# Threshold guesses moved from GpSimd to VectorE, with the sign passes reordered over the batches

### What does this kernel compute?

```python
# x: (4, 256, 256), ctx: (4, 256, 64): 4 batches of 256 rows, 8 tiles of 128 rows
sim = jnp.einsum('bhnd,bhmd->bnm', Q, K) / (jnp.sqrt(jnp.float32(d)) * H)
k = max(1, int(n * TOP_K_RATIO))                    # 76 of 256
threshold = jax.lax.top_k(sim, k)[0][:, :, -1:]     # the 76th largest of each row
sparse_mask = (sim >= threshold).astype(sim.dtype)
A_learned = jax.nn.sigmoid(sim) * sparse_mask
A_learned = (A_learned + jnp.swapaxes(A_learned, -1, -2)) * 0.5
x = x + (1.0 - gamma) * _layernorm(x) + gamma * A_learned
...
x = x + moe(_layernorm(x))                          # 8 experts, 2 for each token, F = 688
```

### Which lines change?

GpSimd keeps one operation for each batch, the deviation. VectorE makes the first guess from it and both corrections, in operations over the two tiles of a batch at once; the factors become constants. The passes on ScalarE go in another order, and the copy of a batch's similarities to SBUF comes behind its last pass, not ahead of it. The statistics of x are cut in three pieces (2, 1 and 5 tiles) that stand between other work of VectorE.

```diff
+AHEAD = tuple((N / 2 - TARGET) / density for density in GUESS_DENSITY)
+PER_SIGN = tuple(-0.5 / density for density in GUESS_DENSITY)
...
-        passes = [(0, 0), (0, 1), (1, 0), (2, 0), (1, 1), (3, 0), (2, 1), (3, 1)]
+        passes = [(0, 0), (1, 0), (0, 1), (2, 0), (3, 0), (1, 1), (2, 1), (3, 1)]
...
             for b, i in passes:
-                if i == STEPS_OF_GUESS - 1:
-                    copy_sim(b)
-                act.wait_ge(guess_ready[b], TPB * (i + 1))
+                act.wait_ge(guess_ready[b], i + 1)
                 for r in range(TPB):
...
+                if i == STEPS_OF_GUESS - 1:
+                    copy_sim(b)
...
+            def first_guess(b):
+
+                t = slice(b * TPB, (b + 1) * TPB)
+                dve.wait_ge(deviation_ready, b + 1)
+                nc.vector.scalar_tensor_tensor(guess[:, t], deviation[:, t], GUESS_AT, mvs[:, t, 0], ALU.mult, ALU.add)\
+                  .then_inc(guess_ready[b], 1)
+                nc.vector.scalar_tensor_tensor(guess_base[:, t], deviation[:, t], GUESS_AT + AHEAD[0], mvs[:, t, 0],
+                                               ALU.mult, ALU.add).then_inc(dve_step, 1)
+                steps[0] += 1
+
+            def next_guess(b, i):
+
+                t = slice(b * TPB, (b + 1) * TPB)
+                dve.wait_ge(signs_counted, TPB * (passes.index((b, i)) + 1))
+                step(nc.vector.tensor_tensor(steepness[:, t], signs[:, t], deviation[:, t], ALU.mult))
+                nc.vector.scalar_tensor_tensor(guess[:, t], steepness[:, t], PER_SIGN[i], guess_base[:, t], ALU.mult,
+                                               ALU.add).then_inc(guess_ready[b], 1)
+                if i < STEPS_OF_GUESS - 1:
+                    dve.wait_ge(guess_ready[b], i + 2)
+                    nc.vector.scalar_tensor_tensor(guess_base[:, t], deviation[:, t], AHEAD[i + 1], guess[:, t],
+                                                   ALU.mult, ALU.add).then_inc(dve_step, 1)
+                    steps[0] += 1
...
-            for b in range(B):
-                sim_statistics(b)
-                if b == 0:
-                    projected(3)
+            sim_statistics(0)
+            projected(3)
+            sim_statistics(1)
+            first_guess(0)
+            sim_statistics(2)
+            first_guess(1)
+            next_guess(0, 0)
+            sim_statistics(3)
+            first_guess(2)
+            x_statistics(0, 2)
+            next_guess(1, 0)
+            first_guess(3)
+            x_statistics(2, 3)
+            next_guess(0, 1)
             dve.wait_ge(const_ready, 1)
             find_threshold(0)
+            next_guess(2, 0)
+            next_guess(3, 0)
+            next_guess(1, 1)
             find_threshold(1)
-            x_statistics()
+            x_statistics(3, NT)
+            x_aggregates()
+            next_guess(2, 1)
             find_threshold(2)
             nc.vector.sem_inc(searched, 1)
+            next_guess(3, 1)
             find_threshold(3)
...
-            guess_slopes(0)
-            next_guess(0, 0)
-            guess_slopes(1)
-            next_guess(0, 1)
-            guess_slopes(2)
-            next_guess(1, 0)
-            guess_slopes(3)
-            next_guess(2, 0)
-            next_guess(1, 1)
-            next_guess(3, 0)
-            next_guess(2, 1)
-            next_guess(3, 1)
+            for b in range(B):
+                t = slice(b * TPB, (b + 1) * TPB)
+                pool.wait_ge(sim_stats, TPB * (b + 1))
+                nc.gpsimd.tensor_tensor(deviation[:, t], mvs[:, t, 1], half[:, t], ALU.pow).then_inc(deviation_ready, 1)
```

More of the change, by code:

```diff
@@ L138, in xattn_moe_kernel @@
         half = sb("half", [P, NT], F32)
-        factors = sb("factors", [P, 2, STEPS_OF_GUESS], F32)
-        slopes = sb("slopes", [P, 2, STEPS_OF_GUESS, NT], F32)
+        steepness = sb("steepness", [P, NT], F32)
         signs = sb("signs", [P, NT], F32)
@@ L266, in xattn_moe_kernel @@
         sim_stats, searched = sem("sim_stats"), sem("searched")
+        deviation_ready = sem("deviation_ready")
         guess_ready = [sem(f"guess_ready{b}") for b in range(B)]
@@ L650, in _ @@
             act.wait_ge(signs_counted, TPB * len(passes))
+            act.wait_ge(sim_copied, B)
             for b in range(B):
@@ L795, in sim_statistics, with x_statistics, x_aggregates @@
                     nc.vector.bn_aggr(mvs[:, b * TPB + r, :], stats_sim[:, b * TPB + r, :]).then_inc(sim_stats, 1)
-            def x_statistics():
+            def x_statistics(first, end):
                 dve.wait_ge(x_loaded, 16)
-                for j in range(NT):
+                for j in range(first, end):
                     nc.vector.bn_stats(stats[:, j, :], xs[:, j, :]).then_inc(dve_step, 1)
-                steps[0] += NT
+                steps[0] += end - first
+            def x_aggregates():
                 dve.wait_ge(dve_step, steps[0])
@@ L822, in find_threshold @@
                 t = b * TPB
-                dve.wait_ge(guess_ready[b], TPB * (STEPS_OF_GUESS + 1))
+                dve.wait_ge(guess_ready[b], STEPS_OF_GUESS + 1)
                 dve.wait_ge(sim_copied, b + 1)
@@ L1160, in _ @@
             nc.gpsimd.memset(half[:], 0.5).then_inc(const_step, 1)
[L1161 to L1164, removed]
+            pool.wait_ge(const_step, 4)
             nc.gpsimd.affine_select(out=ident[:], in_=ones_f[:], compare_op=ALU.is_equal, fill=0.0, base=0,
@@ L1180, in _ @@
             nc.gpsimd.iota(lim[:], pattern=[[P, MAXT]], base=0, channel_multiplier=0, **imprecise).then_inc(const_step, 1)
-            pool.wait_ge(const_step, 17)
+            pool.wait_ge(const_step, 13)
             step(nc.gpsimd.tensor_scalar(lim[:, 2:3], lim[:, 2:3], 1.0, float(CAP_REST), ALU.mult, ALU.add))
             pool.sem_inc(const_ready, 1)
-            def guess_slopes(b):
+            for b in range(B):
                 t = slice(b * TPB, (b + 1) * TPB)
-                bc = [P, 2, STEPS_OF_GUESS, TPB]
@@ L1188, in guess_slopes @@
                 pool.wait_ge(sim_stats, TPB * (b + 1))
[L1189 to L1211, removed]
```

### What does the profiler show before the change?

How to read it: one execution, slowest core, us unless ns; L and a number is a source line. 1 busy time by engine, 2 the same in 40 slices (tenths; PEclk the granted TensorE clock), 3 DMA queues, 4 the chain that set the end, 5 groups by cost and what they waited for, 6 DMA issues and landing times.

```text
span 197.3 us, 3369 instructions
## 1 busy us (share of the span) xinstructions
PE 160.3 (81%) x1155; PEld 154.6 (78%) x1155; DVE 143.5 (73%) x392; ACT 106.7 (54%) x227; POOL 95.1 (48%) x136
## 2 busy tenths in 40 slices
PE   5940001999847999999999999999999999999930
PEld 5830001999837889999999999999999999999920
DVE  5557399988987498859859859849949949955410
ACT  2055898404550158487487487477477477544100
POOL 8278825005343770005835835835844844526260
PEclk9995555699965899999999999999999999999995
DMA  3899200003342249387388388379488321305040
GB/s 85 271 370 358 81 3 0 0 5 106 110 143 83 84 119 316 109 245 218 39 263 262 39 248 270 39 246 278 50 254 265 42 62 11 44 0 57 0 56 0
DMA packets 18499, 25.82 MB, mean 131 GB/s; under 512 B 6832, under 2 KB 12464, under 8 KB 18480
## 3 DMA queue, kind: packets, MB, share of 16 engines
q1 hardware_dynamic: 14464, 20.38, 30.4%
q0 software_dynamic: 3856, 5.06, 15.4%
q10 hardware_dynamic: 160, 0.15, 0.3%
HBM read 21.35 MB, written 4.49 MB: 131 GB/s over the span
## 4 chain that ended last, share of the span: by engine, by line
PE 68%; DVE 13%; POOL 7%; issue 5%; DMA 3%; ACT 1%; ACTq 0%; POOLq 0%; DVEq 0%
PE ps L550 17%; PE ps L509 12%; PE ps L515 12%; PE ps L510 11%; PE ps L376 4%; PE ps L499 3%; PE ps L560 2%; POOL out L1262 2%; DMA ctx_sb<-in_ctxT 1%; PE ps L380 1%; PE ps L421 1%; DVE stats L801 1%; DMA xg<-xn_rows,gather_ids 1%; PE ps L424 1%; POOL deviation L1189 1%
## 5 line engine op out<-in xcount | busy, mean ns | idle before, releaser
L1262 POOL DMA_INDIRECT out<-y,scatter_ids x24 | 39.5, 1645 | 55.2 <-DVE y L1062 50.1
L509 PE MATMUL ps<-xt_hi,w_hi 128*128 128x288 f32 (+1 forms) x176 | 50.3, 301 | 0.1
L510 PE MATMUL ps<-xt_hi,w_lo 128*128 128x288 f32 (+1 forms) x176 | 49.3, 295 | 0.0
L293 DVE TENSOR_TENSOR w_lo<-raw,w_hi 128x688 fp32r<-128x688 f32 (+2 forms) x48 | 39.9, 850 | 0.2
L515 PE MATMUL ps<-xt_lo,w_hi 128*128 128x288 f32 (+1 forms) x176 | 38.1, 298 | 0.0
L376 PE MATMUL ps<-ones_f 128*128 128x128 f32 x84 | 16.3, 368 | 22.8 <-DVEq L971 21.7
L1252 POOL DMA_INDIRECT xg<-xn_rows,gather_ids x24 | 27.7, 1156 | 12.8 <-issue 7.0
L509 PEld LDWEIGHTS ps<-xt_hi,w_hi 128*128 128x128 f32 (+1 forms) x176 | 32.6, 185 | 0.5 <-DVE att L1032 0.4
L376 PEld LDWEIGHTS ps<-ones_f 128*128 128x128 f32 x84 | 15.0, 274 | 22.9 <-DVEq L971 21.8
L510 PEld LDWEIGHTS ps<-xt_hi,w_lo 128*128 128x128 f32 (+1 forms) x176 | 32.8, 187 | 0.0
L716 ACT CAST w_hi<-raw 128x688 fp32r<-128x688 f32 (+1 forms) x42 | 32.5, 791 | 0.2
(11 more groups left out here) (158 smaller groups left out, 263.1 us busy)
## 6 DMA issues: line engine op xcount, KB each, us to landing
raw<-in_down SPq DMA_DIRECT2D x8, 640.0 KB
raw<-in_gate SPq DMA_DIRECT2D x8, 624.0 KB
raw<-in_up SPq DMA_DIRECT2D x8, 624.0 KB
xn_rows<-xn SPq DMA_DIRECT2D x2, 528.0 KB, 3.0
xs<-in_x SPq DMA_DIRECT2D x1, 1024.0 KB, 7.0
raw<-in_down_rest SPq DMA_DIRECT2D x16, 48.0 KB
raw<-in_gate SPq DMA_DIRECT2D x8, 64.0 KB
raw<-in_up SPq DMA_DIRECT2D x8, 64.0 KB
```

What stands on the lines that cost most here:

```text
L293: return ns.tensor_tensor(w_lo[slot][:, c0:c1], raw[slot][:, c0:c1], w_hi[slot][:, c0:c1].bitcast(F32), ALU.subtract)
L509: nc.tensor.matmul(out, w_hi[s][:, c:c + width], xt_hi[:, k, :], start=(k == 0), stop=False)
L510: nc.tensor.matmul(out, w_lo[s][:, c:c + width], xt_hi[:, k, :], start=False, stop=False)
L1262: pool.indirect_dma_start(out=out_rows, in_=y[e % 2][t][:], in_offset=None, out_offset=bass.IndirectOffsetOnAxis(ap=scatter_ids[0:rows, c: ...
```

### How fast was the old version?

| | before |
|---|---|
| median of 3 runs | 199.7 us (199.6 to 199.94) |
| the profiled execution's own time | 199.0 us |
| its span in the profile | 197.3 us |
| granted TensorE clock, mean | 0.9 |
| TensorE matmul busy | 160.3 us (81%) |
| VectorE busy | 143.5 us (73%) |
| ScalarE busy | 106.7 us (54%) |
| GpSimd busy | 95.1 us (48%) |

### What happened to the run time?

New time over old: 0.9865, so faster.

| | before | after |
|---|---|---|
| median | 199.65 us (199.35 to 199.94, 4 runs) | 197.07 us (196.73 to 197.74, 4 runs) |
| ratio | | 0.9865, 95% interval 0.9844 to 0.9885 |
| the profiled execution's own time, its span | 199.0, 197.3 us | 197.37, 195.7 us |
| VectorE busy | 143.5 us | 146.8 us |
| GpSimd busy | 95.1 us | 85.6 us |

The kernel is faster by 2.58 us, 1.3%. VectorE is busy for 3.3 us more in all and still ends the threshold search earlier. The timeline of VectorE after shows why; its columns are start, us, engine, line, operation.

What follows compares the result with a forecast made beforehand. The prediction took VectorE to bound the kernel until the experts start. Removing 6.4 us of waits less 4.2 us of added operations gave about 2.2 us, so 197.5 us was forecast, range 196.6 to 198.8 us.

Steps and rivals of the forecast that it cites:

- VectorE bounds the kernel until the experts start: VectorE's work from first similarities to last threshold, 8.5 to 37.4 us, carries the kernel until the experts.
- stands still twice for GpSimd: In find_threshold, VectorE waits for GpSimd's last guesses, 3.07 us (batch 0) and 3.37 us (batch 1); the change removes 6.4 us.
- VectorE finds its inputs ready wherever it asks: In the threshold search, deviations and sign counts come in time, since other batches' statistics or part of x's fill the time.
- 28 small operations: Work VectorE takes on for 4 first guesses, 4 first corrections and 4 second ones, together 4.0 to 5.0 us.
- the sum: At the end of the last threshold: 6.4 us less 4.2 us, about 2.2 us earlier.
- The shift reaches the end nearly whole: After the last threshold, masks, residuals, router, lists and gathers follow in the same order, passing on nearly all of 2.2 us.
- The fillers of TensorE: Filler products behind the third threshold, 5.04 us; their release moves with VectorE and leads the last threshold by one correction more.
- The way to the other side: VectorE's dependent operations cost 0.4 us each, or TensorE has its lower clock at the masks: about 200.6 us; slower, chance 0.04.

### Why was the prediction right?

The main cause: VectorE bounds the threshold search, and the change takes away its two standstills there, 3.07 and 3.37 us, by taking the guesses out of GpSimd's queue. They are gone in the trace after, and the stage from the first statistics of the similarities to the end of the last threshold takes 26.37 us instead of 28.87. With the guesses moved alone, and the passes and x's statistics left as they were, that stage takes 26.79 us and the kernel 198.17 us against 199.78. The interleaved order of the passes brings nothing: with the guesses left on GpSimd the stage takes 29.44 us and the kernel 200.15; with the guesses on VectorE and x's statistics whole, it takes 26.95 and 26.69 us in two traces with that order and 26.79 without, the kernel 198.22 us with it and 198.17 without. The cut of x's statistics, run in the interleaved order only, is worth 0.32 us of the stage and 0.77 us of the medians.

Step by step:

- *VectorE bounds the kernel until the experts start, and stands still twice for GpSimd, 6.44 us.* Right for the search (behind the token list the first product waits for GpSimd's gathers, as said below), and shown from another side: the statistics of x put into the first standstill, with the guesses left on GpSimd, took the kernel to 196.75 us from 199.78. What counts is that VectorE does not stand still; GpSimd being slow costs nothing where other work fills the time. GpSimd is slow here by the number of its operations and by the price of each: in the trace with the order alone changed, a first guess took it five, 1.74 us from batch to batch (10.03 to 11.77 us), of which the deviation is 0.72; the other four take the remaining 1.0 us, for which VectorE's two need 0.11 to 0.14.
- *VectorE finds its inputs ready wherever it asks.* Right: no wait in the search is left in either trace of the change. Without the pieces of x's statistics it waits 0.23 us for the last deviation.
- *28 small operations cost 4.0 to 5.0 us, 4.2 in the sum.* Too dear. From the rows after, from one start to the next piece of work: the first guesses cost 0.11 to 0.14 us each (0.15 to 0.25 was forecast), the first corrections 0.45 to 0.47 (0.5 to 0.6), the second ones 0.36 to 0.47 (0.35 to 0.4), the dearest being batch 0's, whose threshold starts 0.29 us after the last guess. Together, 0.50 + 1.85 + 1.62 = 3.97 us, just under the forecast's lower end; the 4.2 of the sum lay near that end without a reason given, and the middle, 4.5, would have made the gain 1.9 us. 6.44 - 3.97 = 2.47, and the search is 2.50 us shorter.
- *The shift reaches the end nearly whole.* Right for the stages that follow: masks to token list 24.43 us against 24.42, experts 128.48 against 128.49. The gathers of the first expert, between those two, do not keep still: in the first trace of the change 0.88 us went there, and the span fell by 1.6 us; in its second, 0.18 us went there, the first similarities came 0.27 us sooner, and it fell by 2.6. The medians point the same way. In four of the five measurements with the guesses on VectorE they gained 0.4 to 0.9 us less than the search did (2.04 against 2.50 for the change in its second measurement, 1.61 against 2.08 with the guesses moved alone); in the first measurement of the change, 2.58 us, they did not. Single traces can't say where the medians lose it. That the forecast, 2.2 us, lies between 2.04 and 2.58 is in part luck: the operations cost less than forecast, and a loss behind the search was not in the sum.
- *The fillers of TensorE are released one correction earlier than the last threshold.* True and worth nothing: their start leads the threshold's end by 4.13 us in place of 3.82, and TensorE then waits 0.17 us for the count of missed rows.
- *The way to the other side: dependent operations at 0.4 us each, or the masks at TensorE's lower clock.* Neither came. Dependent operations cost 0.16 to 0.20 us, in one place 0.29, and the granted clock over the first 4 us of the masks' transposes is 1.00, the upper of its two levels, before and after.

On the price of a small operation: "Vector Engine (DVE) Microarchitecture Reference" of the Trainium skill, section 5.2, gives about 75 ns of fixed cost for an instruction when the queue overlaps. The trace agrees for independent ones, 0.04 to 0.08 us from start to start; dependent ones cost 0.16 to 0.20. On the other engine, the Trainium skill's "GPSIMD Engine Reference", section 3.1, says that an instruction passes two software hops on its way, where VectorE's passes one. The rows agree in direction and don't show the hops themselves: GpSimd's dependent small operation started 0.28 us after the last (11.34 to 11.62 us with the order alone changed), VectorE's 0.16 to 0.20.

### What carries over to other kernels?

When one engine bounds a stage and waits for a helper, look first at what the helper has queued ahead of the answer, and at independent work of the bounding engine that could stand in the gap: moving 3.35 us of work (x's statistics) by one line brought at least as much here, 3.03 us, as giving the bounding engine 28 small operations. The two together were not run, and with that work moved a standstill of 3.65 us is still left. Price moved operations by whether each needs the one before (up to 0.20 us against up to 0.08 here), and group them over tiles. When a change has several parts, take each out alone: here the order of the passes brought nothing that the runs can tell. Compare stages between traces before comparing medians: here the stage the change acts on came out the same to 0.01 us in both traces of the change (to 0.3 us in both with the statistics whole), while whole executions of one kernel lay up to 2.2 us apart. Then look at the medians too: they hold what a single trace can miss.

### What did the runs show of the hardware that was not expected?

- The second indirect gather of expert 0, on GpSimd, took 0.94 or 0.95 us in five traces and 1.44, 1.47 and 1.56 us in three, and the first product came 0.5 to 0.9 us later in those. All three are kernels with the guesses on VectorE, of which there are five traces; the same code showed 0.94 us in the two others, so it varies between executions. None of the three traces with the guesses on GpSimd has it. Whether the move makes it more frequent, and why, is open.
- The first similarities also vary: VectorE's first statistics start between 8.25 and 9.22 us, at a granted TensorE clock of 1.00 from 7 to 10 us in all eight traces. Most of it lies in TensorE's matmuls of the first batch's similarities just ahead (four in the chain of each trace, 128x256, f32), which took 0.93 to 1.71 us, and goes along with the DMA traffic: 0.93 and 0.99 us where the DMA engines' share from 7.4 to 8.2 us was 0.38 and 0.54; 1.11, 1.20 and 1.34 at 0.72, 0.60 and 0.79; 1.67 and 1.71 at 0.90 and 0.92. One trace, 1.71 at 0.74, stands apart. No run changed the traffic, so the cause is not shown.
- Runs of the kernels with the guesses on VectorE spread over 1.0 to 2.2 us, those of before over 0.8 and 1.6 us in its sets of 11 and 24 runs. The two stretches above are the only ones in the traces that differ by more than 0.3 us between two traces of one kernel.
